# Attention kernel: logit rows ordered by head, mask work moved to VectorE and ScalarE, scores from 64-column products

## The edit

Five things are changed together.

1. Rows of logits stand by head and then by query (`h * e + i`) where they stood by query and then by head. `kq`, `bk_x`, `is_head` and `heads` follow; the copies into `kq` write runs of 5 where they wrote every fourth element, and the products of `heads` with `wvT` read contiguous runs where they read every fourth element.
2. The scores are two products with 64 columns of weights, one for each half of the set, where they were four with 32 columns.
3. GpSimd no longer expands the queries (`q_two`) or converts the mask: VectorE and ScalarE do. Their mask load is issued by ScalarE.
4. The prologue is put in another order: the first six `kq` products no longer wait for `u_ready` as a whole, the last two and the bias product go behind the first layer of set 0, and the last mask products go into step 1. The first layer of set 0 waits for the first copies of `kq` alone.
5. At the end the last pooling goes ahead of the last block's values, and two runs of six transposes that only keep TensorE busy become runs of five.

```diff
-    STAY_WARM = 6
-    LOGITS, SOFT, HEADS, FIRST = 5, 6, 7, 2
-    KQ_BANKS = ((2, 5), (3, 4), (6, 7), (2, 5))
+    STAY_WARM = 5
+    LOGITS, SOFT, HEADS, FIRST, QBK = 5, 6, 7, 2, 3
+    KQ_BANKS = ((2, 5), (3, 4), (6, 7), (4, 5))
...
 (GpSimd)
-            rest_of_queries()
-            keep_masks()
             pool.wait_ge(other_made, 2)
             pool.wait_ge(shift_made, 4)
-            pool.wait_ge(own_kept, 4)
+            pool.wait_ge(own_kept, 1)
...
 (TensorE, first_layer)
                 if n == 0:
-                    pe.wait_ge(kq_kept_a, 2 * H)
+                    pe.wait_ge(kq_kept_a, 2)
                 if n == 1:
-                    pe.wait_ge(own_kept, 1)
+                    pe.wait_ge(qbk_picked, 2)
 (TensorE, scores_of)
-                for g in range(G):
-                    ins = mm(bank[LOGITS][32 * g:32 * g + 32, 0:w], (w3_x if n < NF else w3_last)[:, g % 2, :],
-                             h2[:, g // 2, 0:w], False, True)
+                for ab in range(2):
+                    ins = mm(bank[LOGITS][ab * A:(ab + 1) * A, 0:w],
+                             (w3_x if n < NF else w3_last)[:, :, :].rearrange("p r m -> p (r m)"),
+                             h2[:, ab, 0:w], False, True)
 (TensorE, block_values)
-                                     view(heads, (((t % 2) * C + c) * BLK + k0) * G * H * E + h,
-                                          [(H * E, sets), (H, e)]), c == 0, c == C - 1)
+                                     view(heads, (((t % 2) * H + h) * BLK + k0) * C * G * E + c * G * e,
+                                          [(C * G * E, k1 - k0), (1, G * e)]), c == 0, c == C - 1)
 (TensorE, step)
                 if n == 0:
-                    turn_rows()
+                    prepare_heads(H - 1)
...
                 if n == 0:
-                    prepare_masks()
+                    turn_rows()
+                    prepare_bias()
+                    first_masks()
...
+                if n == 1:
+                    last_masks()
 (TensorE, prepare_heads: before, all eight products waited for u_ready)
+                if i == 2:
+                    pe.wait_ge(u_ready, 2)
 (TensorE, the end)
+            pool_rows(NS - 1)
+
             pe.wait_ge(heads_ready, NS - 1)
             block_values(NB, bank[4], 0, NF - BLOCKS[NB][0], E, 0, False)
-            pool_rows(NS - 1)
...
 (ScalarE)
             keep_query()
+            rest_of_queries()
             keep_q()
             take_turned(0, 0)
             take_turned(0, 1)
-            keep_heads()
-            keep_rows()
+            for i in range(H - 1):
+                keep_heads(i)
...
 (VectorE)
-                dve.tensor_copy(view(heads, ((t % 2) * C * BLK + n - b0) * G * H * E,
-                                     [(BLK * G * H * E, C), (H * E, G), (1, H * e)]),
-                                bank_view(HEADS, 0, [(P, C), (32, G), (1, H * e)]))
+                dve.tensor_copy(view(heads, ((t % 2) * H * BLK + n - b0) * C * G * E,
+                                     [(e, C * G), (BLK * C * G * E, H), (1, e)]),
+                                bank_view(HEADS, 0, [(32, C * G), (e, H), (1, e)]))
...
             first_queries()
+            small_weights()
             sum_rows()
             dve.wait_ge(rows_summed, 2)
-            small_weights()
+            row_sums()
+            rest_of_queries()
+            keep_masks()
+            keep_query_part()
             dve.wait_ge(q_two_ready, C)
             times_query(0, 0)
-            keep_query_part()
-            row_sums()
+            keep_heads(0)
             times_query(0, 1)
-            keep_heads()
+            keep_heads(1)
+            keep_heads(2)
```

More of the change, by code:

```diff
@@ L103, in rec_kernel @@
         pooled = sb("pooled", [P, D])
-        heads = sb("heads", [P, 2, C, BLK * G, H * E])
+        heads = sb("heads", [P, 2, H, BLK, C * G * E])
         interest = sb("interest", [P, 2, C, BR])
@@ L286, in _ @@
                                pattern=[[-1, P]], channel_multiplier=1).then_inc(ident_ready, 1)
-            pool.dma_start(mask_i[:, :, :], mask[0:NF * GB, :].rearrange("(n b) s -> b n s", b=GB)
-                           ).then_inc(ld_mask, 16)
-            pool.dma_start(mask_i_last[:, :], mask[NF * GB:B, :]).then_inc(ld_mask_last, 16)
+            pool.memset(kq[:, :, 0:NF * G, H * E:32], 0.0).then_inc(cleared, 1)
+            pool.memset(kq[:, :, NF * G:NS * G, H * E_LAST:32], 0.0).then_inc(cleared, 1)
             pool.memset(bk_x[:, :, :, :], 0.0).then_inc(cleared, 1)
@@ L293, in _ @@
             pool.memset(w3_last[:, :, :], 0.0).then_inc(cleared, 1)
-            for sel in (is_head, is_head_last):
-                pool.memset(sel[:, :, :], 1.0).then_inc(cleared, 1)
-            for sel in (is_int, is_int_last):
+            for sel in (is_head, is_head_last, is_int, is_int_last):
                 pool.memset(sel[:, :, :], 0.0).then_inc(cleared, 1)
[L298 to L307, removed]
+            pool.wait_ge(cleared, 10)
+            for h in range(H):
+                for sel, e in ((is_head, E), (is_head_last, E_LAST)):
+                    at_least(pool, rows_made, 2 * h)
+                    pool.affine_select(out=sel[:, :, :], in_=sel[:, :, :], compare_op=ALU.not_equal, fill=1.0,
+                                       base=-h * e, pattern=[[-32, G], [-1, e]],
+                                       channel_multiplier=1).then_inc(rows_made, 1)
             for sel, e in ((is_int, E), (is_int_last, E_LAST)):
@@ L312, in _ @@
                                    channel_multiplier=1).then_inc(rows_made, 1)
-            pool.memset(kq[:, :, 0:NF * G, H * E:32], 0.0).then_inc(cleared, 1)
-            pool.memset(kq[:, :, NF * G:NS * G, H * E_LAST:32], 0.0).then_inc(cleared, 1)
             pool.dma_start(rows_b[:, :, :].rearrange("p i d -> p (i d)"),
@@ L350, in finish_block @@
                 pool.dma_start(out[b0 * GB:b1 * GB, :], y[side, :]).then_inc(stored, 16)
[L352 to L371, removed]
             def own_masks(n0, n1):
@@ L390, in _ @@
                 if n == 2:
+                    pool.wait_ge(own_kept, 4)
                     own_masks(2, NS)
@@ L486, in turn_p @@
                 if n == 0:
-                    pe.wait_ge(own_kept, 4)
+                    pe.wait_ge(own_kept, 1)
                 for j in range(J):
@@ L513, in turn_pooled @@
                     pe.wait_ge(b_mix_ready, 1)
+                if n == 0:
+                    pe.wait_ge(own_kept, 4)
                 for t in range(NB):
@@ L564, in step @@
                     block_values(t, bank[HEADS][:, D:2 * D], 0, BLOCKS[t][1] - BLOCKS[t][0], E, 0, True)
+                if n == 0:
+                    pe.wait_ge(kq_kept_a, 2 * H)
+                    pe.wait_ge(kq_kept_v, 2 * H)
                 if here(0):
@@ L614, in prepare_query @@
                 turn(0, 1)
[L616 to L657, removed]
+            def prepare_heads(i):
+                t, c = i // 2, i % 2
+                if i == 0:
+                    pe.wait_ge(ld_wk, 16)
+                    pe.wait_ge(q_kept, C)
+                if i == 2:
+                    pe.wait_ge(u_ready, 2)
+                if i == H - 1:
+                    pe.wait_ge(kq_kept_v, 4)
+                for odd in range(2):
+                    side = slice(odd * HD, (odd + 1) * HD)
+                    mm(bank[KQ_BANKS[i][odd]][:, :], wk_n[side, t, c * P:(c + 1) * P], q_e[side, t, :]
+                       ).then_inc(kq_done, 1)
@@ L659, in turn_rows @@
             def turn_rows():
-                pe.wait_ge(kq_kept_a, 2 * H - 2)
-                pe.wait_ge(kq_kept_v, 2 * H - 2)
+                pe.wait_ge(kq_kept_a, 6)
+                pe.wait_ge(kq_kept_v, 6)
                 pe.wait_ge(rows_summed, 2)
@@ L666, in turn_rows, with prepare_bias, own_mask, first_masks @@
                              ident[:, :]).then_inc(rows_turned, 1)
+            def prepare_bias():
+                pe.wait_ge(bk_ready, 1)
+                for t in range(C):
+                    ins = mm(bank[QBK][:, :], bk_x[:, t, :, :].rearrange("p g m -> p (g m)"), q_e[:, t, :],
+                             t == 0, t == C - 1)
+                ins.then_inc(qbk_done, 1)
+            def own_mask(into, n0, n1):
+                mm(into[:, 0:(n1 - n0) * S], to_row[:, :], mask_b[:, n0:n1, :].rearrange("b n s -> b (n s)")
+                   ).then_inc(own_done, 1)
+            def first_masks():
+                pe.wait_ge(rows_kept, 2)
+                pe.wait_ge(mask_ready, 2)
+                own_mask(bank[SOFT], 0, 10)
+                own_mask(bank[HEADS], 10, 20)
+                pe.wait_ge(cleared, 10)
+                pe.wait_ge(w2T_ready, 1)
+                pe.wait_ge(w3_ready, 1)
+            def last_masks():
+                pe.wait_ge(own_kept, 2)
+                own_mask(bank[HEADS], 20, NF)
+                mm(bank[HEADS][:, 5 * S:6 * S], to_row_last[:, :], mask_b_last[:, :]).then_inc(own_done, 1)
```

(82 more changed lines are left out.)

## The program it belongs to

```python
act_in = concatenate([qe, history, qe - history, qe * history], axis=-1)
h = prelu(act_in @ W1.T + b1, a1)                      # A = 64
h = prelu(h @ W2.T + b2, a2)
scores = where(mask, (h @ W3.T + b3)[..., 0], -inf)
interest = einsum('bs,bsd->bd', softmax(scores), history)
q, k, v = query @ Wq.T + bq, history @ Wk.T + bk, history @ Wv.T + bv   # 4 heads
logits = where(mask, einsum('bhqd,bhkd->bhqk', q, k) / sqrt(HD), -inf)
mha = einsum('bhqk,bhkd->bhqd', softmax(logits), v).reshape(B, D) @ out_w.T + out_b
z = concatenate([interest, mha]) @ Wo.T + bo
y = prelu(layernorm(z) * ln_w + ln_b, ao)
```

## Where the time went without the edit

| what | value |
|---|---|
| median of 3 runs | 291.38 us (290.4 to 291.86) |
| the profiled execution | 291.66 us, its span 289.9 us |
| TensorE (PE) busy | 272.1 us (94%) |
| VectorE (DVE) busy | 171.8 us (59%) |
| ScalarE (ACT) busy | 111.0 us (38%) |
| GpSimd (POOL) busy | 68.6 us (24%) |
| share of the chain that ended last | PE 83%, DVE 7%, issue 4%, POOL 3%, DMA 2%, ACT 1% |

### Profiler output for the unedited kernel

The page is one execution under the profiler, slowest core; times in us unless marked ns, Lnnn a source line. Parts: engine busy times, 40 slices in busy tenths (PEclk is TensorE's granted clock), DMA queues, the critical chain, the costliest instruction groups (busy, mean ns, idle before and its releaser), DMA issues.

```text
span 289.9 us, 5884 instructions
## 1 busy us (share of the span) xinstructions
PE 272.1 (94%) x2436; PEld 145.1 (50%) x2436; DVE 171.8 (59%) x360; ACT 111.0 (38%) x197; POOL 68.6 (24%) x92
## 2 busy tenths in 40 slices
PE   7938989999999999999999999999999999998992
PEld 6713444564455446454555464545554654455551
DVE  2995565864575654655756546557666465573623
ACT  3415434443444334244443333445434334452220
POOL 8910090000000000860000008500000095000540
PEclk9977999999999999999999999999999999999998
DMA  7999003134233440443134404523345030000000
GB/s 185 372 371 341 1 1 117 54 123 148 75 81 136 147 145 2 145 163 101 68 127 145 147 0 145 164 90 92 112 146 147 1 87 17 2 0 2 2 11 10
DMA packets 17751, 30.61 MB, mean 106 GB/s; under 512 B 2290, under 2 KB 4436, under 8 KB 17726
## 3 DMA queue, kind: packets, MB, share of 16 engines
q1 hardware_dynamic: 16174, 29.00, 30.1%
q0 software_dynamic: 368, 0.95, 1.0%
q10 hardware_dynamic: 1184, 0.30, 0.6%
HBM read 29.72 MB, written 0.52 MB: 104 GB/s over the span
## 4 chain that ended last, share of the span: by engine, by line
PE 83%; DVE 7%; issue 4%; POOL 3%; DMA 2%; ACT 1%; POOLq 0%; ACTq 0%; DVEq 0%
PE psum L405 64%; PE psum L421 14%; PE psum L519 2%; DMA w_n<-in_w_t_dram 2%; PE psum L490 2%; DVE is_row L871 1%; DVE h L962 1%; DVE w1uT L859 1%; POOL zn L335 0%; DVE qhT L955 0%; DVE heads L1003 0%; POOL y L344 0%; DVE h L976 0%; POOL rstd L333 0%; ACT kq L750 0%
## 5 line engine op out<-in xcount | busy, mean ns | idle before, releaser
L759 ACT COPY hT<-psum 128x1000 f32<-128x1000 f32 (+1 forms) x52 | 50.9, 979 | 77.8 <-PE psum L421 76.8
L955 DVE TENSOR_TENSOR qhT<-hT,q_two 128x1000 f32<-128x1000 f32 (+1 forms) x52 | 62.1, 1194 | 11.2 <-ACT hT L759 8.6
L962 DVE TENSOR_TENSOR h<-psum,u 128x500 f32<-128x500 f32 (+1 forms) x26 | 17.4, 670 | 62.5 <-PE psum L405 62.5
L421 PE MATMUL psum<-ident,hist 125*128 125x125 f32 (+1 forms) x416 | 53.7, 272 | 0.0
L405 PE MATMUL psum<-hT,w1T 128*64 128x500 f32 (+1 forms) x208 | 48.7, 588 | 1.2 <-ACT kq L752 1.2
L421 PEld LDWEIGHTS psum<-ident,hist 125*128 125x128 f32 (+1 forms) x416 | 44.5, 141 | 10.3 <-issue 10.2
L405 PE MATMUL psum<-qhT,w1T 128*64 128x500 f32 (+1 forms) x208 | 47.4, 576 | 0.0
L323 POOL TENSOR_TENSOR masks<-other,own 128x250 f32<-128x250 f32 x25 | 15.5, 635 | 98.1 <-DVE small L984 97.9
L976 DVE SCALAR_TENSOR_TENSOR h<-h,columns_c 128x500 f32<-128x500 f32 (+1 forms) x26 | 19.4, 745 | 19.4 <-ACT h L766 12.8
L405 PEld LDWEIGHTS psum<-qhT,w1T 128*64 128x64 f32 x208 | 15.1, 137 | 27.9 <-issue 25.8
L405 PE MATMUL psum<-hist,p_w 125*32 125x256 f32 (+1 forms) x416 | 27.8, 385 | 0.2 <-DVE p_w L995 0.2
(11 more groups left out here) (146 smaller groups left out, 267.0 us busy)
## 6 DMA issues: line engine op xcount, KB each, us to landing
hist<-in_history_dram SPq DMA_DIRECT2D x50, 512.0 KB, 4.7
hist<-in_history_dram SPq DMA_DIRECT2D x2, 300.0 KB, 3.9
query_n<-in_query_dram SPq DMA_DIRECT2D x2, 256.0 KB, 4.1
woT<-in_wo_t_dram SPq DMA_DIRECT2D x1, 512.0 KB, 12.1
rows_b<-in_rows_dram POOLq DMA_DIRECT2D x1, 384.0 KB, 6.2
out_dram<-y POOLq DMA_DIRECT2D x3, 120.0 KB, 4.9
w_n<-in_w_t_dram ACTq DMA_DIRECT2D x1, 256.0 KB, 5.0
wqT<-in_wq_t_dram SPq DMA_DIRECT2D x1, 256.0 KB, 5.5
```

Of the source, the lines that this page charges most:

```text
L421: ins = pe.transpose(bank[c][:, x * rows_:(x + 1) * rows_], hist[0:rows_, n % RING, 2 * ab + g, j, c * P:(c + 1) * P], ident[0:rows_, 0:ro ...
L759: act.copy(hT_of(n, ab), psum[:, 0:2, 0:width]).then_inc(hT_ready, 1)
L955: dve.tensor_tensor(view(qhT, ab * 2 * W, dims), view(hT, (n % 2) * C * 4 * W + ab * 2 * W, dims), q_two[:, :, at:at + count].unsqueeze(3) ...
L962: dve.tensor_tensor(h1[:, 0:count * SJ].rearrange("p (x s) -> p x s", s=SJ), bank[FIRST + n % 3][:, 0:count * SJ].rearrange("p (x s) -> p ...
```

## Timing with the edit

The kernel now needs 4.0% less time.

The changed kernel takes 279.38 us (median of 4 runs, 279.2 to 279.47), the kernel before 291.02 us: a ratio of 0.9597, 95% interval 0.957 to 0.9625, 11.6 us less. The prediction was 276.0 us, range 272.3 to 281.0: the way and the range hold, but the gain is 3.4 to 3.8 us smaller than forecast (3.4 from this median of the kernel before, 3.8 from the 291.38 us that the prediction started from). The profiled execution took 279.47 us, its span 277.7 us.

A forecast was written before the change was run, and what follows sets the result against it. TensorE, 94% busy, was taken to bound the kernel. Gains of 8.5, 4.3, 2.5 and 0.5 us sum to 15.8 us; less a little for new short waits, this gave 276.0 us, range 272.3 to 281.0.

The forecast's parts named there:

- The prologue: Before the first layer of set 0: no TensorE idling for `u`, full clock, first layer ending near 21 us; gain 8.5 us.
- The block values: Products of 120 columns at block ends: contiguous reads cost 0.055 us each where strided ones cost 0.119; gain 4.3 us.
- The scores: Score products in each set: four records cost 0.46 us where eight cost 0.60; 0.1 us times 26, gain 2.5 us.
- The end: End of the kernel: two transposes fewer and the pooling earlier; gain 0.5 us.
- The way to slower: Scores: two 64-column products don't overlap, 1.5 us a set in place of 0.6, time 301 us; chance of slower 0.02.

## Review

### Why the prediction held its range and missed a quarter of the gain

The measured gain, 11.6 us by the medians and 12.2 us by the traces, has two sources: a prologue that is 8.5 us shorter, and block-end products that read contiguous data, 3.6 us. The prediction had a third, the scores, which gave nothing.

**The prologue: forecast 8.5 us, measured 8.76 less 0.24 us for the mask products that now lie in set 1.** The size held. The main cause is that TensorE no longer stands idle for `u`. Before, a sum of 20 elements on VectorE took 3.93 us beside GpSimd's 4.60 us mask conversion. An operation ahead of it took 2.61 us beside GpSimd's copies of the queries, where 0.28 us is its time without them. `u`, the query's part of the first layer, came late, TensorE idled 4.95 us, the granted clock fell to 0.50 (the 1.2 GHz level), and the eight products that make `kq` took 6.62 us. Three runs take this apart:

- With only GpSimd's work moved to VectorE and ScalarE, the kernel took 285.68 us, 5.3 us less than before; the sum took 0.17 us and the operation ahead of it 0.27 us. The eight products started 2.9 us earlier and took 3.96 us.
- With only that work given back to GpSimd in the changed kernel, it took 280.54 us, 1.2 us more than the changed kernel. VectorE was held for 4.53 us in one copy of 20 elements, but TensorE had four products that did not need `u`.
- With the stall left in and TensorE merely kept busy through the idle time, the kernel before took 289.01 us, 1.6 us less, and the eight products 4.03 us. In the trace, that alone was worth 2.6 us of the first layer's start.

In the first two of them TensorE idled 1.05 and 1.39 us, and the clock stayed at 1.00. So the two remedies overlap: taking GpSimd out is worth 5.3 us alone and 1.2 us on top of the new order. A sum of their single gains would be too large. What of the rest belongs to the order and what to the shorter copies (0.64 to 0.67 us where they took 1.04) was not run apart.

Part of the agreement is luck. The forecast counted one stalled operation, and there were two. It had the first layer end near 21 us because VectorE would have `qhT`, the history times the query, whole at about 19 us. `qhT` was whole at 17.8 us, and the first layer still ended at 21.0 us, because TensorE itself had no gap from 8.00 us on.

The Trainium skill, in the page "SBUF — State Buffer", section "SBUF: two separate sides", says that VectorE and GpSimd share a pair of ports, that a VectorE instruction needs it when it has two inputs in SBUF (beside a GpSimd instruction that reads SBUF) or runs in a mode with two ports, and that whichever takes it first holds it for its whole instruction while the other stands still. The traces agree in the main: the sum, which has two such inputs, took 3.93 us beside 4.60 us and 0.17 to 0.18 us with GpSimd silent, and one copy took 4.53 us beside 4.57 us. The sum was recorded as done 0.57 us before the conversion, so "whole instruction" is not borne out to the last part of it.

**The block values: forecast 4.3 us, measured 3.6 us (three times 0.88, 0.59 and 0.40 us).** The products that take the pooled rows through `wvT` read contiguous data where they read every fourth element. The mechanism was right and the size a little off: I priced the strided products of 120 columns at 0.119 us and the contiguous ones at 0.055 us, a saving of 0.064 us each, and the sets show 0.88/16 = 0.055 us. By busy time the contiguous ones take 3.1/48 = 0.065 us, but busy time also holds what comes once for a group of sixteen. Start to start they follow at 0.10 us a pair, 0.05 us each, and the strided ones at 0.22 us a pair, 0.11 us each: it is the strided price, taken from busy time, that was too high. With the strided reads put back alone the kernel took 282.64 us, 3.3 us more than the changed one, and the products were busy 0.121 us each.

**The scores: forecast 2.5 us, measured 0.0 us. This is the step that failed.** It said that the eight 32-column records cost 0.60 us a set, that four 64-column ones would cost 0.46, and that 0.1 us a set of this would remain. The 0.60 us was busy time, which also holds the tail of a pipelined product and a step that neither form avoids. Start to start, the products took 0.54 us before. The form itself is not cheaper: issued a second time, four 64-column records added 0.42 us to a set (9.36 us against 8.94), and the eight 32-column records follow at 0.21 us for each four, also 0.42 us. The rest of the 0.54 us is 0.12 us between 32-column and 64-column products, where the weight load does not run ahead. Before, that step lay behind the scores; now it lies in front of them, and pooling to scores grew from 0.89 to 1.00 us. From the start of pooling to the second half of the first layer it is 3.16 us before and 3.15 us now. A set takes 8.94 us in both kernels, and with the scores put back alone the kernel took 278.91 us against 279.38.

The Trainium skill, in the page "TensorEngine Tiling (Array Packing)", section "Key Properties", says that a change of the tiling mode, unlike a change of the tile, drains TensorE. The traces agree: the first weight load of another width starts with its product, those of the same width 0.21 us ahead, and the price is 0.11 us ahead of the first product of the new width and 0.05 us behind it.

**The end: forecast 0.5 us, measured 0.1 us** beyond the block values' own 0.40 us. The pooling now comes first and ScalarE's scaling of the pooled rows runs under other work. But the scaled rows were ready at 268.56 us (ScalarE, 0.47 us from 268.09), and TensorE turned them only at 269.16 us, behind one of the runs of five transposes that only keep it busy:

```profile
268.56 0.77 PE L382 MATMUL psum<-ident 128*128 128x128 f32 x5
...
269.16 0.38 PE L495 MATMUL psum<-ident,pooled 128*128 128x128 f32 x2
```

In the kernel before the rows were ready at 281.23 us and turned from 281.33 us. So 0.5 us of the end was given back there; whether the kernel would be faster without these transposes was not run.

**The way to slower** (64-column products one behind another, 1.5 us a set) did not come: four records take 0.47 us in place.

### What to carry to other kernels

Price a changed product by the start-to-start spacing from the product before it to the product after it, not by its busy time. If the new form only moves the place where the array's tile width changes, nothing is gained. Look in a prologue for tiny VectorE operations of several microseconds beside a GpSimd instruction. Their delay can reach TensorE whole, and where its clock falls in the idle time, the work behind it is slowed as well: filling the idle time alone was worth 1.6 us here. Busy work meant to keep that clock up has to be looked at again after each change, since it can come to stand in the way. Two cures for the same idle time do not add up, so size the second on the profile that the first leaves behind.

### What the runs showed of the hardware that was not expected

- Reading every fourth float32 element, a stride of 16 bytes, TensorE was busy 0.119 to 0.121 us for a product of 120 columns, against 0.065 us contiguous. Start to start, a pair of them took 0.22 us against 0.10 us.
- Copies of 500 columns from PSUM that wrote every fourth element took 1.04 us on ScalarE and on VectorE; with runs of five elements they took 0.64 and 0.67 us.
- The same mask conversion, 20 partitions of 1250 elements from int32 to bfloat16, took 4.60 us on GpSimd and 1.44 us on VectorE.
- The step from 32-column to 64-column products cost 0.11 us ahead of the first wider product and 0.05 us behind it, together more than a whole 64-column record of 250 columns (0.105 us).
